# A row recurrence on TensorE: W loaded ahead of x's last eight rows, longer pieces of x, five groups' statistics joined early, and products of zeros while the loads run

## The chip, the cores and the metric

The kernel runs on one NeuronCore of one Trainium2 chip. The metric is the device time of one execution in microseconds; the median of three runs of the kernel before is 1675.72 us.

## The reference, cut to what matters

x has shape (4, 1024, 48, 48) in float32: images, channels, rows, columns. Only the middle tap of W (1024 x 1024) is used.

```python
x = x + conv(group_norm(x), W, b)          # group_norm: 32 channels a group, over all rows
def step(carry, x_row):                    # conv: first down the rows, then up
    new = relu(einsum('oc,ncw->now', Wm, carry) + bb) + x_row
    return new, new
_, ys = scan(step, xs[0], xs[1:])                      # rows 1..47
_, ys2 = scan(step, down[-1], down[:-1], reverse=True) # rows 46..0
```

Each row depends on the one before it, and the first row already needs the mean and the deviation of its channel groups over all 48 rows.

## The kernel before, in words

**Two stages.** The head reads all of x once for the statistics, loads W, and makes row 0 of the normalised input. The main stage is 283 jobs on TensorE, one for each third of a row (16 columns of four images, called a chunk) of 47 rows down and 47 rows up, and one to finish. Every job is 24 matmuls with 512 moving columns: eight blocks of input channels, and for each hi x hi (L549), hi x lo of W (L552) and lo x hi (L554), because W and the row are split in a rounded part (`w_hi`, `st_hi`) and a rest (`w_lo`, `st_lo`). Job j works on chunk j and on the other half of the channels of chunk j-1.

**The head, loads.** x is read in six groups of eight rows, from the bottom up; the last group, `LAST`, holds rows 0 to 7. SP issues every load into two areas of eight rows, `d_ring` and `x_ring`, in turn (L223): four loads for a group, each with two channel tiles, in pieces of 1,536 bytes for each row and partition. From the third group on each waits until VectorE has read what lay at its place. The last group comes as eight loads of one channel tile, in pieces of 768 bytes (L230), and stays in `x_ring`, as the main stage begins with these rows. Then W comes as 16 tiles of 128 x 512 (L235), in pieces of 2,048 bytes, into rows 1 to 7 of `d_ring`.

**The head, statistics.** VectorE runs `bn_stats` (L397) once for each group, channel tile and image: 192 instructions over 384 elements, which write six numbers each into `turn`. In the last group, after the four `bn_stats` of a tile, four `bn_aggr` (L408) join the six groups' 36 numbers of the tile before into mean and variance. When all 32 pairs are there (`moments_ready`), a chain follows: TensorE averages over channel groups (L514), VectorE forms deviations, TensorE averages these (L517), ScalarE takes the root (L341), VectorE refines the reciprocal root (L429 to L437), and `first_normalise` (L442, L445) and `first_split` (ScalarE L334 for hi, VectorE L449 for lo) make the first row for TensorE: first the upper half of chunk 0's channels, then the lower half, then chunk 1, then chunk 2.

**The head, W.** ScalarE rounds the 16 tiles of W (L330) between its steps of the chain. GpSimd subtracts for 13 of the tiles (L274), VectorE for the last three (L463), after chunks 1 and 2 have been normalised and before chunk 2 is split. GpSimd's next work is `normalise` (L285, L287) for the first two chunks of row 1, two operations each.

**The main stage.** VectorE and ScalarE turn a job's result back into channels (L469, L474, L358), ScalarE adds the bias and rectifies (L367), VectorE adds the row (L489), ScalarE rounds (L376) and GpSimd makes the rest (L306). Job j can begin its halves when chunk j-3 has been split.

Of the kernel before, what the change touches and what calls it, by code (L numbers as in the profile page):

```python
# [12 lines left out]
P = 128  # L13
# [19 lines left out]
STAT_CHUNKS = 4  # L33
TC = K // STAT_CHUNKS
# [8 lines left out]
W_POOL = 13  # L43
LAST_PIECES = ((0, 2), (2, 4))
# [30 lines left out]
def build(nc, x_rows, w_t, bias, down_rows, out_rows):  # L75
    with ExitStack() as ctx:
# [31 lines left out]
        bn = turn[:, 0:K * NI * GROUPS * BN_DIM].rearrange("p (c s) -> p c s", c=K * NI)  # L108
        raw_area = d_ring[:, 1:RING, :].rearrange("p r e -> p (r e)")
        w_raw = [raw_area[:, t * HALF:(t + 1) * HALF] for t in range(W_TILES)]  # L110
# [10 lines left out]
        def w_cols(w, o, k):  # L121
            return w[:, k, o * HALF:(o + 1) * HALF]

# [47 lines left out]

        stat_loaded = [[sem(f"stat_loaded{a}_{c}") for c in range(STAT_CHUNKS)] for a in range(2)]
        last_loaded = [sem(f"last_loaded{k}") for k in range(K)]
# [4 lines left out]
        w_lo_rest_ready = sem("w_lo_rest_ready")  # L178
        stats_done = sem("stats_done")
        const_ready = sem("const_ready")  # L180
        bn_step = sem("bn_step")
        moments_ready = sem("moments_ready")
# [30 lines left out]
        def _(sp):  # L213

            for g in range(LAST):
                area = g % 2
                ring = (d_ring, x_ring)[area]
                h0 = H - RING * (g + 1)
                for c in range(STAT_CHUNKS):
                    if g >= 2:  # L220
                        sp.wait_ge(stats_done, (g - 2) * STAT_CHUNKS + c + 1)
                    cols = slice(c * TC * COLS, (c + 1) * TC * COLS)
                    sp.dma_start(ring[:, :, cols],  # L223
                                 x_rows[h0:h0 + RING, :, cols].rearrange("h p e -> p h e")
                                 ).then_inc(stat_loaded[area][c], 16)
            for k in range(K):
                if k % TC == 0:
                    sp.wait_ge(stats_done, (LAST - 2) * STAT_CHUNKS + k // TC + 1)
                cols = slice(k * COLS, (k + 1) * COLS)
                sp.dma_start(x_ring[:, :, cols], x_rows[0:RING, :, cols].rearrange("h p e -> p h e")  # L230
                             ).then_inc(last_loaded[k], 16)
            sp.wait_ge(stats_done, LAST * STAT_CHUNKS)
            for t in range(W_TILES):
                o, k = w_place(t)
                sp.dma_start(w_raw[t], w_t[k, :, o * HALF:(o + 1) * HALF]  # L235
                             ).then_inc(w_loaded[t], 16)
# [87 lines left out]
        def _(act):  # L324
# [13 lines left out]
            for t in range(3):  # L338
# [3 lines left out]
            for t in range(3, K):  # L342
                w_round(t)
            first_split(0, 0, KB, K)
            first_split(1, 0, 0, KB)
            for t in range(K, K + 3):
                w_round(t)
            first_split(2, 1, 0, K)
            for t in range(K + 3, W_TILES):
                w_round(t)  # L350
# [37 lines left out]
        def _(dve):  # L388
            dve.memset(group_avg[:, :], 0.0).then_inc(bn_step, 1)
            dve.wait_ge(bn_step, 1)  # L390
            for q in range(0, P, GN_GROUP):
                dve.memset(group_avg[q:q + GN_GROUP, q:q + GN_GROUP], 1.0 / GN_GROUP)
            dve.memset(eps[:, :], GN_EPS).then_inc(const_ready, 1)

            def channel_stats(ring, g, tiles):
                for i in range(tiles.start * NI, tiles.stop * NI):
                    final = dve.bn_stats(bn[:, i, g * BN_DIM:(g + 1) * BN_DIM], stat_cols(ring, i))  # L397
                return final

            for g in range(LAST):  # L400
                for c in range(STAT_CHUNKS):
                    dve.wait_ge(stat_loaded[g % 2][c], 16 * (g // 2 + 1))
                    channel_stats((d_ring, x_ring)[g % 2], g, range(c * TC, (c + 1) * TC)).then_inc(stats_done, 1)

            def channel_moments(k):
                dve.wait_ge(stats_done, LAST * STAT_CHUNKS + k + 1)
                for i in range(k * NI, (k + 1) * NI):
                    final = dve.bn_aggr(moments[:, i, :], bn[:, i, :])  # L408
                final.then_inc(moments_ready, 1)

            for k in range(K):
                dve.wait_ge(last_loaded[k], 16)
                channel_stats(x_ring, LAST, range(k, k + 1)).then_inc(stats_done, 1)
                if k >= 1:
                    channel_moments(k - 1)
            channel_moments(K - 1)

            dve.wait_ge(mean_summed, 1)
            dve.wait_ge(moments_ready, K)
# [37 lines left out]
            first_normalise(2, 1, 0, K)  # L457
            first_normalise(3, 2, 0, K)
            first_split(2, 1, 0, K)
            for t in range(W_POOL, W_TILES):  # L460
                o, k = w_place(t)
                dve.wait_ge(w_hi_ready, t + 1)
                dve.tensor_tensor(w_cols(w_lo, o, k), w_raw[t], w_cols(w_hi, o, k).bitcast(F32),  # L463
# [120 lines left out]
```

## Time and profile before

| | us |
|---|---|
| median of three runs (1675.72 to 1675.76) | 1675.72 |
| the profiled execution | 1675.48 |
| its span | 1673.7 |
| TensorE busy in the span | 1544.9 |
| from the start to the first matmul of job 0 | 121.35 |

The span runs from the first instruction to the last in the profiled execution; 1.78 us of that execution's own time lie outside it. A row of the timeline gives the start in us, the duration in us, the engine, line, operation, what is written from what, the count of instructions merged into the row and, in brackets, how long the engine had been idle and what ended the idle time. PEld is TensorE's loading of stationary operands, which runs beside its matmuls. Times below are from the start of the span.

### The profile page before, as it was taken

The page shows a single profiled execution, that of the slowest core. Times are in us where ns is not written, and L with a number is a line of the kernel's source. Part 1 is how long each engine was busy: PE and PEld are TensorE (multiplying, and loading weights), DVE is VectorE, ACT ScalarE, POOL GpSimd, SP SyncE. Part 2 cuts the span into 40 slices and gives each one's busy share as a digit, 9 for nine tenths or more (in the row PEclk, how much of TensorE's full clock was granted, in tenths as well). Part 3 has the DMA queues.
Part 4 walks back from the last instruction along what each step waited for, and adds up shares of the span by engine and source line. Part 5 has one row for each costly group of instructions (what it writes and reads, how often), then busy time and mean ns, then how long its engine had stood idle before and what let it go on. Part 6 is the DMA issues. An engine that isn't in the chain of part 4 may idle for free.

```text
span 1673.7 us, 23460 instructions
## 1 busy us (share of the span) xinstructions
PE 1544.9 (92%) x6796; PEld 1273.4 (76%) x6796; DVE 1171.2 (70%) x3360; ACT 1301.2 (78%) x4061; POOL 956.9 (57%) x1093
## 2 busy tenths in 40 slices
PE   0019999999999999999999999999999999999998
PEld 0007888888888888888888888888888888888886
DVE  7997676666666667667666666666766766666666
ACT  0017888888888888888888888888888888888887
POOL 0027766676666676676666555555555555555554
PEclk9999999999999999999999999999999999999999
DMA  9982323232232323232001434343433434343211
GB/s 350 373 280 76 114 76 114 76 114 92 99 106 84 113 77 114 85 105 76 1 1 39 146 138 159 125 170 116 167 137 147 148 136 170 114 170 131 96 58 57
DMA packets 61937, 207.04 MB, mean 124 GB/s; under 512 B 4208, under 2 KB 33136, under 8 KB 61808
## 3 DMA queue, kind: packets, MB, share of 16 engines
q1 hardware_dynamic: 61664, 205.54, 34.5%
q8 instruction: 54, 0.88, 0.2%
q14 instruction: 75, 0.61, 0.1%
q10 hardware_dynamic: 144, 0.00, 0.0%
HBM read 136.32 MB, written 69.21 MB: 123 GB/s over the span
## 4 chain that ended last, share of the span: by engine, by line
PE 90%; DMA 4%; DVE 4%; SPq 1%; ACT 1%; issue 0%; POOL 0%; ACTq 0%; DVEq 0%
PE bank L554 30%; PE bank L549 30%; PE bank L552 30%; DMA x_ring<-x_rows 2%; DMA d_ring<-x_rows 2%; DVE turn L397 1%; SPq L223 1%; DVE turn L474 0%; ACT turn L367 0%; DVE moments L408 0%; DVE d_ring L442 0%; DVE d_ring L445 0%; DVE w_lo L463 0%; DVE st_lo L449 0%; ACT turn L358 0%
## 5 line engine op out<-in xcount | busy, mean ns | idle before, releaser
L549 PE MATMUL bank<-w_hi,st_hi 128*128 128x512 f32 (+1 forms) x2264 | 881.9, 390 | 7.5 <-ACT st_hi L334 6.8
L554 PE MATMUL bank<-w_hi,st_lo 128*128 128x512 f32 (+1 forms) x2264 | 882.0, 390 | 1.9 <-DVE st_lo L449 1.6
L552 PE MATMUL bank<-w_lo,st_hi 128*128 128x512 f32 (+1 forms) x2264 | 881.6, 389 | 0.0
L306 POOL TENSOR_TENSOR st_lo<-d_ring,st_hi 128x256 fp32r<-128x256 f32 x650 | 463.6, 737 | 580.8 <-ACT st_hi L376 580.8
L358 ACT ACTIVATE turn<-turn 32x128 f32<-32x128 f32 x2256 | 696.8, 309 | 72.1 <-DVE turn L469 48.1
L474 DVE STREAM_TRANSPOSE turn<-bank 32x128 f32<-32x128 f32 x2256 | 709.5, 314 | 35.5
L549 PEld LDWEIGHTS bank<-w_hi,st_hi 128*128 128x128 f32 (+1 forms) x2264 | 424.4, 187 | 97.0 <-ACT st_hi L334 7.0
L554 PEld LDWEIGHTS bank<-w_hi,st_lo 128*128 128x128 f32 (+1 forms) x2264 | 424.3, 187 | 93.7 <-DVE st_lo L449 3.3
L552 PEld LDWEIGHTS bank<-w_lo,st_hi 128*128 128x128 f32 (+1 forms) x2264 | 424.5, 187 | 89.6 <-issue 0.6
L367 ACT ACTIVATE turn<-turn,bias_sb 128x128 f32<-128x128 f32 (+1 forms) x1132 | 362.3, 391 | 41.7 <-DVE turn L474 3.9
L376 ACT ACTIVATE st_hi<-d_ring 128x256 fp32r<-128x256 f32 x650 | 237.1, 415 | 138.1 <-DVE d_ring L489 138.1
L489 DVE TENSOR_TENSOR d_ring<-turn,xn 128x256 f32<-128x256 f32 x282 | 107.7, 423 | 199.8 <-ACT turn L367 199.8
L489 DVE TENSOR_TENSOR d_ring<-turn,d_ring 128x256 f32<-128x256 f32 x281 | 106.9, 422 | 197.4 <-ACT turn L367 197.4
L300 POOL TENSOR_TENSOR x_ring<-x_ring,d_ring 128x512 f32<-128x512 f32 x143 | 184.7, 1292 | 7.2 <-DVE d_ring L489 7.2
L469 DVE STREAM_TRANSPOSE turn<-bank 128x256 f32<-128x256 f32 (+1 forms) x283 | 127.3, 450 | 48.3 <-PE bank L554 47.7
L287 POOL TENSOR_TENSOR xn<-xn,gn_rstd 128x512 f32<-128x512 f32 x141 | 150.2, 1065 | 11.1
L285 POOL TENSOR_TENSOR xn<-x_ring,gn_mean 128x512 f32<-128x512 f32 x141 | 150.7, 1069 | 0.0
L514 PE MATMUL bank<-moments,group_avg 128*128 128x32 f32 x2 | 0.6, 396 | 112.5 <-DVE moments L408 112.5
L330 ACT ACTIVATE w_hi<-d_ring 128x512 fp32r<-128x512 f32 x16 | 8.9, 618 | 106.6 <-DMA d_ring<-w_t 106.5
L514 PEld LDWEIGHTS bank<-moments,group_avg 128*128 128x128 f32 x2 | 0.5, 310 | 112.5 <-issue 112.5
L274 POOL TENSOR_TENSOR w_lo<-d_ring,w_hi 128x512 fp32r<-128x512 f32 x13 | 18.6, 1462 | 113.1 <-ACT w_hi L330 113.1
L397 DVE BATCH_NORM_STATS2 turn<-d_ring 128x6 f32<-128x384 f32 x96 | 45.3, 546 | 11.0 <-DMA d_ring<-x_rows 11.0
(31 smaller groups left out, 82.8 us busy)
## 6 DMA issues: line engine op xcount, KB each, us to landing
x_ring<-x_rows SPq DMA_DIRECT2D x88, 768.0 KB, 7.0
out_rows<-x_ring SPq DMA_DIRECT2D x47, 768.0 KB, 4.1
down_rows<-d_ring SPq DMA_DIRECT2D x40, 768.0 KB, 4.1
d_ring<-down_rows SPq DMA_DIRECT2D x40, 768.0 KB, 5.7
d_ring<-x_rows SPq DMA_DIRECT2D x12, 1536.0 KB, 16.2
x_ring<-x_rows SPq DMA_DIRECT2D x8, 1536.0 KB, 16.4
d_ring<-w_t SPq DMA_DIRECT2D x16, 256.0 KB, 7.7
out_rows<-x_ring SPq DMA_DIRECT2D x1, 384.0 KB, 2.3
```

The source lines that it names most:

```text
L285: pool.tensor_tensor(dst, x_chunk(h, c), table(gn_mean), ALU.subtract).then_inc(centred, 1)
L287: pool.tensor_tensor(dst, dst, table(gn_rstd), ALU.mult).then_inc(xn_ready, 1)
L300: pool.tensor_tensor(x_chunk(h, c), x_chunk(h, c), by_image(d_chunk(h, c)), ALU.add).then_inc(out_ready, 1)
L306: final = pool.tensor_tensor(slot(st_lo, at, b * KB, (b + 1) * KB), d_chunk(row_of(i), i % CHUNKS, b * KB, (b + 1) * KB), slot(st_hi, at, ...
L358: final = act.activation(target(j, q, u), source(blocks, q, u), ACT.Copy)
L367: final = act.activation(cols, cols, ACT.Relu, bias=bias_sb[:, k:k + 1])
L376: final = act.activation(slot(st_hi, at, b * KB, (b + 1) * KB), d_chunk(row_of(i), i % CHUNKS, b * KB, (b + 1) * KB), ACT.Copy)
L474: final = dve.transpose(target(j, q, u), source(bank[j % BANKS], q, u))
L489: dve.tensor_tensor(here, product_of(j, i), addend, ALU.add).then_inc(y_ready, 1)
L549: pe.matmul(out, stationary(st_hi, j, k), w_cols(w_hi, o, k), start=(n == 0), stop=False)
L552: pe.matmul(out, stationary(st_hi, j, k), w_cols(w_lo, o, k), start=False, stop=False)
L554: last = pe.matmul(out, stationary(st_lo, j, k), w_cols(w_hi, o, k), start=False, stop=final)
```

## The change

- The loads of a group are now listed in `LOADS`: for the first five groups two loads of four channel tiles each, in pieces of 3,072 bytes; for the last group three loads of two tiles and two loads of one tile.
- Groups 0, 2 and 4 go to `x_ring`, groups 1 and 3 to `d_ring` (before it was the other way round). The last group goes to `x_ring` as before, now waiting for the statistics of group 4.
- W is issued after group 4 and ahead of the last group, once group 3 has been read out of `d_ring`.
- VectorE joins the statistics of the first five groups by 32 `bn_aggr` over 30 numbers each, before the last group, multiplies the variances by their count, and in the last group joins 9 numbers instead of 36 for each channel tile and image.
- ScalarE rounds all of W before the root; GpSimd subtracts for all 16 tiles; VectorE's three subtractions are gone, and it splits chunk 1 before it normalises chunk 2. GpSimd begins `normalise` when both halves of chunk 0 are normalised (`first_row` at 2) and no longer when the scale is ready.
- TensorE multiplies zeros at the start (84 matmuls, after `const_ready`, which now also waits for a memset of zeros), and does eight matmuls of 128 columns in float32 between the second average and the first job.

```diff
-STAT_CHUNKS = 4
-TC = K // STAT_CHUNKS
+LOADS = (((0, 4), (4, 8)),) * LAST + (((0, 2), (2, 4), (4, 6), (6, 7), (7, 8)),)
+EARLY = RING * COLS // NI * LAST
+WARM = 8
-        bn = turn[:, 0:K * NI * GROUPS * BN_DIM].rearrange("p (c s) -> p c s", c=K * NI)
+        bn = turn[:, 0:K * NI * LAST * BN_DIM].rearrange("p (c s) -> p c s", c=K * NI)
+        bn_late = turn[:, K * NI * LAST * BN_DIM:K * NI * (LAST * BN_DIM + BN_DIM + 3)].rearrange("p (c s) -> p c s", c=K * NI)
+        def landing(g):
+            return x_ring if g % 2 == 0 or g == LAST else d_ring
+        def stats_count(g, k1):
+            return sum(len(p) for p in LOADS[:g]) + [b for _, b in LOADS[g]].index(k1) + 1
+        def stats_free(g, k1):
+            older = g - 1 if g == LAST else g - 2
+            return stats_count(older, min(b for _, b in LOADS[older] if b >= k1))
...
+            def load_group(g):
+                ring = landing(g)
+                h0 = H - RING * (g + 1)
+                for n, (k0, k1) in enumerate(LOADS[g]):
+                    if g >= 2:
+                        sp.wait_ge(stats_done, stats_free(g, k1))
+                    cols = slice(k0 * COLS, k1 * COLS)
+                    sp.dma_start(ring[:, :, cols], x_rows[h0:h0 + RING, :, cols].rearrange("h p e -> p h e")
+                                 ).then_inc(stat_loaded[g][n], 16)
             for g in range(LAST):
...
-            sp.wait_ge(stats_done, LAST * STAT_CHUNKS)
+                load_group(g)
+            sp.wait_ge(stats_done, stats_count(LAST - 2, K))
             for t in range(W_TILES):
                 o, k = w_place(t)
+                sp.dma_start(w_raw[t], w_t[k, :, o * HALF:(o + 1) * HALF]).then_inc(w_loaded[t], 16)
+            load_group(LAST)
...
-            for t in range(W_POOL):
+            for t in range(W_TILES):
...
-            pool.wait_ge(gn_ready, 1)
+            pool.wait_ge(first_row, 2)
...
+            dve.memset(bn_late[:, :, BN_DIM:BN_DIM + 1], float(EARLY))
+            dve.wait_ge(stats_done, stats_count(LAST - 1, K))
+            for i in range(K * NI):
+                final = dve.bn_aggr(bn_late[:, i, BN_DIM + 1:BN_DIM + 3], bn[:, i, :])
+            final.then_inc(early_ready, 1)
+            dve.wait_ge(early_ready, 1)
+            early_var = bn_late[:, :, BN_DIM + 2]
+            dve.tensor_scalar(early_var, early_var, float(EARLY), None, ALU.mult).then_inc(early_ready, 1)
+            def channel_moments(n):
+                k0, k1 = LOADS[LAST][n]
+                dve.wait_ge(stats_done, stats_count(LAST, k1))
+                if n == 0:
+                    dve.wait_ge(early_ready, 2)
+                for i in range(k0 * NI, k1 * NI):
+                    final = dve.bn_aggr(moments[:, i, :], bn_late[:, i, :])
                 final.then_inc(moments_ready, 1)
+            for n, (k0, k1) in enumerate(LOADS[LAST]):
+                dve.wait_ge(stat_loaded[LAST][n], 16)
+                channel_stats(LAST, k0, k1).then_inc(stats_done, 1)
+                if n >= 1:
+                    channel_moments(n - 1)
+            channel_moments(len(LOADS[LAST]) - 1)
...
             first_normalise(2, 1, 0, K)
+            first_split(2, 1, 0, K)
             first_normalise(3, 2, 0, K)
-            first_split(2, 1, 0, K)
-            for t in range(W_POOL, W_TILES):
...
             first_split(3, 2, 0, K)
...
             pe.wait_ge(const_ready, 1)
-            pe.wait_ge(moments_ready, K)
+            zeros = st_lo[:, 0, :]
+            for n in range(24):
+                pe.matmul(bank[n % 4][:, 0:zeros.shape[1]], zeros[:, 0:P], zeros, start=True, stop=True)
+            for parts in (2, 4):
+                rows = P // parts
+                for n in range(8 * parts):
+                    at = slice(n % parts * rows, (n % parts + 1) * rows)
+                    pe.matmul(bank[n % parts][:, 0:zeros.shape[1]], zeros[at, 0:P], zeros[at, :], start=True, stop=True)
+            for n in range(12):
+                pe.matmul(bank[n % 4][:, 0:2 * P], zeros[:, 0:P], zeros[:, 0:2 * P], start=True, stop=True)
+            pe.wait_ge(moments_ready, len(LOADS[LAST]))
             pe.matmul(bank[6][:, 0:K * NI], group_avg[:, :], moments[:, :, 0],
...
+            for n in range(WARM):
+                pe.matmul(bank[5][:, 0:P], group_avg[:, :], group_avg[:, :], start=True, stop=True)
```

## Rows read from the trace of the kernel before

**Rows 1.** The page: the span, the chain that ended last, ScalarE's rounding of W.
```profile
span 1673.7 us, 23460 instructions
PE 90%; DMA 4%; DVE 4%; SPq 1%; ACT 1%; issue 0%; POOL 0%; ACTq 0%; DVEq 0%
L330 ACT ACTIVATE w_hi<-d_ring 128x512 fp32r<-128x512 f32 x16 | 8.9, 618 | 106.6 <-DMA d_ring<-w_t 106.5
```

**Rows 2.** Stretches: stretch, length, five engines' busy time (instructions), clock, DMA share, GB/s.
```profile
200.00:1600.00 1400.00, 1400.00 (x6178) 1159.27 (x6177) 959.77 (x2833) 1178.06 (x3690) 856.60 (x987) 1.00 0.31 111
10.00:20.00 10.00, 0.00 (x0) 0.00 (x0) 9.11 (x20) 0.00 (x0) 0.00 (x0) 1.00 1.06 373
98.00:100.00 2.00, 0.00 (x0) 0.00 (x0) 2.00 (x8) 0.00 (x0) 0.00 (x0) 1.00 1.10 329
109.00:111.00 2.00, 0.00 (x0) 0.00 (x0) 2.00 (x6) 1.75 (x3) 1.15 (x1) 1.00 1.06 387
1011.00:1012.00 1.00, 1.00 (x6) 0.84 (x5) 0.96 (x4) 0.96 (x4) 1.00 (x3) 1.00 1.03 430
```

**Rows 3.** The timeline: VectorE's first eight `bn_stats`.
```profile
7.78 3.78 DVE L397 BATCH_NORM_STATS2 turn<-d_ring 128x6 f32<-128x384 f32 x8 [6.15 <-DMA d_ring<-x_rows]
```

**Rows 4.** The chain of waits, end of the statistics: start, us, what.
```profile
88.25 7.45 DVE turn L397 x16
...
108.38 0.74 DVE moments L408 x4
109.12 1.79 DVE turn L397 x4
110.91 1.46 DVE moments L408 x8
```

**Rows 5.** The timeline, from the moments to the first half of chunk 0.
```profile
112.48 0.50 PEld L514 LDWEIGHTS bank<-moments,group_avg 128*128 128x128 f32 x2 [112.48 <-issue]
...
113.65 0.19 DVE L424 TENSOR_TENSOR spread<-spread,moments 128x32 f32<-128x32 f32 x1
...
114.57 0.29 ACT L341 ACTIVATE gn_std<-bank,eps 128x32 f32<-128x32 f32 x1 [3.43 <-PE bank L517]
...
115.45 6.52 POOL L274 TENSOR_TENSOR w_lo<-d_ring,w_hi 128x512 fp32r<-128x512 f32 x5 [1.88 <-ACT w_hi L330]
115.57 1.20 DVE L434 SCALAR_TENSOR_TENSOR delta<-spread,gn_var 128x32 f32<-128x32 f32 x1
...
118.03 1.42 DVE L442 TENSOR_TENSOR d_ring<-x_ring,gn_mean 128x256 f32<-128x256 f32 x1
...
120.88 0.42 ACT L334 ACTIVATE st_hi<-d_ring 128x256 fp32r<-128x256 f32 x1 [3.43 <-DVE d_ring L445]
...
122.29 0.43 DVE L445 TENSOR_TENSOR d_ring<-d_ring,gn_rstd 128x256 f32<-128x256 f32 x1
```

**Rows 6.** The timeline: VectorE and GpSimd while the first jobs run.
```profile
123.55 0.69 DVE L442 TENSOR_TENSOR d_ring<-x_ring,gn_mean 128x512 f32<-128x512 f32 x1
...
124.27 1.65 DVE L445 TENSOR_TENSOR d_ring<-d_ring,gn_rstd 128x512 f32<-128x512 f32 x1
...
132.13 1.50 POOL L285 TENSOR_TENSOR xn<-x_ring,gn_mean 128x512 f32<-128x512 f32 x1
...
137.04 0.43 DVE L469 STREAM_TRANSPOSE turn<-bank 64x256 f32<-64x256 f32 x1
```

**Rows 7.** The timeline, matmuls 1, 11, 27, 85 and 102 of the jobs.
```profile
121.35 0.69 PE L549 MATMUL bank<-w_hi,st_hi 128*64 128x512 f32 x1 [6.82 <-ACT st_hi L334]
...
126.15 0.58 PE L549 MATMUL bank<-w_hi,st_hi 128*64 128x512 f32 x1
...
131.08 0.50 PE L554 MATMUL bank<-w_hi,st_lo 128*128 128x512 f32 x1 [0.67 <-DVE st_lo L449]
...
145.86 0.50 PE L549 MATMUL bank<-w_hi,st_hi 128*128 128x512 f32 x1 [0.68 <-ACT st_hi L376]
...
150.22 0.39 PE L554 MATMUL bank<-w_hi,st_lo 128*128 128x512 f32 x1
```

More of the change, by code:

```diff
@@ L42 @@
 W_TILES = 16
-W_POOL = 13
-LAST_PIECES = ((0, 2), (2, 4))
 XN_AHEAD = 2
@@ L122, in w_cols @@
             return w[:, k, o * HALF:(o + 1) * HALF]
+        raw_area = d_ring[:, 1:RING, :].rearrange("p r e -> p (r e)")
+        w_raw = [raw_area[:, t * HALF:(t + 1) * HALF] for t in range(W_TILES)]
+        def landing(g):
[5 more added lines that the diff above has]
+            return stats_count(older, min(b for _, b in LOADS[older] if b >= k1))
         def stat_cols(ring, i):
@@ L170, in product_of @@
             return channels[j % 2][:, :, half * Q:(half + 1) * Q]
-        stat_loaded = [[sem(f"stat_loaded{a}_{c}") for c in range(STAT_CHUNKS)] for a in range(2)]
-        last_loaded = [sem(f"last_loaded{k}") for k in range(K)]
+        stat_loaded = [[sem(f"stat_loaded{g}_{n}") for n in range(len(LOADS[g]))] for g in range(GROUPS)]
         bias_loaded = sem("bias_loaded")
@@ L181, in build @@
         bn_step = sem("bn_step")
+        early_ready = sem("early_ready")
         moments_ready = sem("moments_ready")
@@ L337, in _ @@
             act.activation(table_probe[:, :], eps[:, 0:1], ACT.Sqrt)
-            for t in range(3):
+            for t in range(W_TILES):
                 w_round(t)
@@ L392, in _, with channel_stats @@
                 dve.memset(group_avg[q:q + GN_GROUP, q:q + GN_GROUP], 1.0 / GN_GROUP)
+            dve.memset(st_lo[:, 0, :].bitcast(F32), 0.0)
             dve.memset(eps[:, :], GN_EPS).then_inc(const_ready, 1)
-            def channel_stats(ring, g, tiles):
-                for i in range(tiles.start * NI, tiles.stop * NI):
-                    final = dve.bn_stats(bn[:, i, g * BN_DIM:(g + 1) * BN_DIM], stat_cols(ring, i))
+            def channel_stats(g, k0, k1):
+                ring = landing(g)
+                for i in range(k0 * NI, k1 * NI):
+                    out = bn[:, i, g * BN_DIM:(g + 1) * BN_DIM] if g < LAST else bn_late[:, i, 0:BN_DIM]
+                    final = dve.bn_stats(out, stat_cols(ring, i))
@@ L398, in channel_stats @@
                 return final
             for g in range(LAST):
[L401 to L408, printed above, removed]
-                final.then_inc(moments_ready, 1)
@@ L411, in _ @@
[L411 to L416, printed above, removed]
+                for n, (k0, k1) in enumerate(LOADS[g]):
+                    dve.wait_ge(stat_loaded[g][n], 16)
+                    channel_stats(g, k0, k1).then_inc(stats_done, 1)
+            dve.memset(bn_late[:, :, BN_DIM:BN_DIM + 1], float(EARLY))
@@ new lines, in _ @@
+            dve.wait_ge(stats_done, stats_count(LAST - 1, K))
[10 more added lines that the diff above has]
+                    dve.wait_ge(early_ready, 2)
+                for i in range(k0 * NI, k1 * NI):
+                    final = dve.bn_aggr(moments[:, i, :], bn_late[:, i, :])
+                final.then_inc(moments_ready, 1)
@@ L518, in _ @@
                       start=True, stop=True).then_inc(var_summed, 1)
-            def wait_w(ready, rest, o, k):
-                t = w_order(o, k)
-                if rest is None or t < W_POOL:
-                    pe.wait_ge(ready, t + 1)
-                else:
-                    pe.wait_ge(rest, t - W_POOL + 1)
+            for n in range(WARM):
+                pe.matmul(bank[5][:, 0:P], group_avg[:, :], group_avg[:, :], start=True, stop=True)
             def wait_split(ready, first, j, n):
```

38 lines of the change are left out of this document (4 added, 34 removed).

## The prediction

> **What bounds the kernel now.** I read the page first, for the span and the chain that ended last: 90% of it is TensorE, and the rest is the head [rows 1]. Then the stretches: from 200 to 1600 us TensorE is busy all the time, 6,178 matmuls in 1,400 us, one every 0.2266 us [rows 2]. The change leaves these matmuls alone, so it can only move the moment from which they run without a gap. Third, the timeline from 0 to 150 us for the head. Two marks are enough. T0 is the end of the last `bn_aggr`: 110.91 + 1.46 = 112.37 us [rows 4]. Matmul 102 of the jobs (counted in the timeline, 24 to a job) starts at 150.22 us, and no later one shows a wait [rows 7]. At full pace 101 matmuls take 101 x 0.2266 = 22.89 us, so the stream is as late as if it had begun at 127.33, which is 14.96 us after T0. I call this the lag. The time changes by (shift of T0) + (change of the lag).
>
> The lag consists of 8.98 us from T0 to the first matmul at 121.35 and of 5.98 us lost afterwards: the first ten matmuls took 4.80 us up to 126.15 in place of 2.27, some 0.43 us apiece, TensorE's lower level of 1.2 GHz, after it had been idle for 6.82 us, though the clock column shows 1.00 there [rows 2, 7]; three waits for splits cost about 0.9, 0.5 and 1.3 us (the first and the last are at 131.08 and 145.86 [rows 7]); and 0.8 us is a pace of some 0.23 us in this stretch.
>
> **T0: the transfers.** Before, the first five groups are bound by the transfers: VectorE takes 3.78 us for a load and then idles until the next, at 373 GB/s with pieces of 1,536 bytes [rows 2, 3]. A load of 8 x 128 x 1,536 bytes is 1.573 MB, 4.22 us. The rate goes with the piece: 768 bytes 329, 1,536 bytes 373, 2,048 bytes (W) 387 GB/s [rows 2]. Per piece on one of 16 queues: 768 x 16 / 329 = 37.4 ns, 65.9 ns, 84.7 ns. That is a line with 0.0368 ns a byte and 9.3 ns fixed. For 3,072 bytes it gives 122.4 ns, 402 GB/s. It isn't shown before, so both ends: 373 (no gain at all) and 430, which rows of 6,144 bytes reach in the main stage [rows 2]. I take 402: it lies between measured lengths, and the line meets three of them.
>
> The first data move at about 2.9 us (VectorE starts at 7.78, less 4.22 for the load, less about 0.6 from data to start [rows 3]). Five groups are 31.46 MB: 78.3 us at 402, up to 81.2. W, 4.19 MB at 387, takes 10.8, up to 92.1. The last group's loads of two tiles take 4.22 each and those of one tile 0.786 MB / 329 = 2.39. So VectorE can begin the five pieces at 96.9, 101.1, 105.3, 107.7 and 110.1 us. The queue stays fed: SP may issue W once group 3 is read, at about 73.6, when some 8 us of group 4 are still to come, and the last group's places are read by 89.3.
>
> **T0: VectorE.** Sixteen `bn_stats` take 7.45 us [rows 4], under the 7.83 us of a load of 3.146 MB, so VectorE keeps up. Group 4 is read by 81.8 + 7.5 = 89.3. The 32 early `bn_aggr` cost at most 32 x 0.185 (0.74 / 4 [rows 4]) = 5.9 us, so with the multiplication they end at about 95.6, 1.3 us ahead of the first piece: hidden. Without that cover they would cost up to 6 us. A GpSimd operation beside the memset and the multiplication could hold each for up to 1.2 us [rows 5], which would make the first piece up to 0.4 us late; I take 0.
>
> In the last group VectorE is the bound, no longer the transfers. Eight `bn_stats` take 3.58 (2 x 1.79), and behind every piece but the first come the `bn_aggr` of the piece before. Their price over 9 numbers is not shown. Above, it is 0.185 us each, as over 36; below, 0.046, if it goes wholly with the numbers (9 of 36), which would put T0 at +1.2. From 32 to 256 numbers a partition an operation grows from 0.19 to 0.43 us [rows 5], 1.07 ns a number, by which 27 fewer would save only 0.03. I take 0.13, nearer to this row. Then: piece 2 from 101.1 to 104.7, eight joins 1.04 to 105.8; piece 3 to 109.4 and 110.4; piece 4 (1.79) to 112.2 and 113.2; piece 5 to 115.0, four and four joins to 116.1. T0 is 116.2, which is 3.9 later than before. With 0.10 it is 115.2 (+2.8), with 0.185 it is 118.0 (+5.6).
>
> **The lag: to the first matmul.** ScalarE's 16 roundings (8.9 us [rows 1]) and GpSimd's 16 subtractions (1.24 to 1.30 each [rows 5], 20 us from about 83) end by 103, beside the statistics. So nothing of GpSimd lies beside VectorE's chain. That is what the four operations on the path pay for today: an operation of 128x32 took 1.20 us where one with no GpSimd beside it took 0.19; 128x256 took 1.42 where one took 0.43 [rows 5]. Four such (L434, L437, L442, L445) give back 2 x 0.98 + 2 x 0.97 = 3.9 us: the first half is ready at T0 + 5.1. The two bounds are 0 and 4.0; the operations stand in the rows in both states, so I take 3.9.
>
> The eight float32 matmuls run in the gap that ScalarE and VectorE leave. Two loads of weights took 0.50 in one average [rows 5], and at the lower clock 128 columns in four passes are 0.43 us, so eight are 3.4 us, from T0 + 2.0 to 5.5: 0.3 us too long. In exchange TensorE isn't idle for 6.8 us ahead of job 0. Before, the pace rose 4.8 us after the first matmul; counted from the first of the eight it rises at about T0 + 6.8, so some four of the jobs' matmuls are slow in place of ten.
>
> **The lag: first jobs.** Third matmul: VectorE normalises two halves and splits the first, done at T0 + 6.0; two slow matmuls from 5.5 end at 6.3. Two more slow ones add 0.3: the stream stands at T0 + 6.3 - 0.45 + 0.3 = 6.2. GpSimd's four operations of `normalise` (1.50 each [rows 6]) now start at T0 + 5.5 and lie beside VectorE's splits and chunk 1, with 1.65 for 128x512 in place of 0.69 [rows 6]. Chunk 1 is normalised at about 10.7, its hi is there at 11.4 and its lo at 12.5. Job 1 comes at 6.2 + 5.4 = 11.6 and wants lo at 12.1: 0.4 us. Then the waits end: VectorE's three subtractions of W are gone, `turn_blocks` of job 0 begins at T0 + 16 (before: 137.04 [rows 6], T0 + 24.7), and matmul 85, which waited until 8.8 us after that, is wanted at T0 + 25.7 and has its operand at 24.8. With 0.5 for the slower pace the lag is 6.2 + 0.4 + 0.5 = 7.1 us, between 6.2 (chunk 1 unhindered) and 8.1 (below).
>
> The zeros run from about 2 us for less than 35 us, and TensorE's next work is at 116: by the idle stretch of 6.82 us that was followed by slow matmuls [rows 7], nothing is left of them then. Price 0, and the memset ahead of them lies in VectorE's idle 6.15 us [rows 3]. `first_row` as GpSimd's release holds nothing back that a job wants before T0 + 20.
>
> **Sum.** +3.9 (T0) - 7.9 (lag, 14.96 to 7.1) = -4.0 us. On the profiled execution (span 1673.7 and 1.78 around it, 1675.48): 1671.5. Its own time is 0.24 below the median of the runs, so a median nearer to 1671.7 is as possible.
>
> On the transfers a rule speaks against the change. The Trainium skill, "DMA: Bandwidth & Descriptors", section "Bandwidth", says that for transfers between HBM and SBUF the HBM side binds at about 358 GB/s for a core. By that, longer pieces bring nothing, and the time would be that of the first rival. The measured 373, 387 and 430 are above this figure, so I leave it a small chance.
>
> **Rivals.**
> 1. *The transfers end last, and it gets slower.* If the pieces of 3,072 bytes move at 373 GB/s, five groups end at 87.2, W at 98.1, and the pieces of the last group can begin at 102.9, 107.1, 111.3, 113.7 and 116.1. VectorE ends at 122.1: T0 +9.8, in all +1.9, 1677.4 us. It speaks for it that W now stands wholly ahead of the last byte of x (10.8 us), where before it ran beside the chain. The point from which it decides: five groups in more than 82.3 us, that is under 382 GB/s. Against it is the line through three lengths.
> 2. *Joins of 9 numbers cost what those of 36 do.* T0 +5.6, in all -2.3: 1673.2. For it: the price of short operations is mostly fixed.
> 3. *The pace stays low, or chunk 1 comes late.* If TensorE's clock rises only 4.8 us after the first matmul of the jobs, the stream stands at T0 + 7.6 and with the pace at 8.1: -3.0, 1672.5. Against it: the eight matmuls follow the averages without a break.
> 4. *All goes well:* joins of 0.10, lag 6.2: 2.8 - 8.8 = -6.0, 1669.5.
>
> **How the numbers follow.** Forecast 0.52, with a range of its own of 1670.3 to 1672.6; rival 1 0.12; rival 2 0.13; rival 3 0.13; rival 4 0.10. What this kernel's measurement can tell from no change is about 0.2%, 3.35 us: faster is below 1672.4, slower above 1679.1. Faster: nearly all of the forecast, rival 4 and half of rival 3, 0.65. Same: rival 2, the rest of 3, and most of rival 1, 0.30. Slower: transfers at under 366 GB/s, 0.05. The range of 1669.0 to 1675.5 leaves out rival 1 and little else.
>
> **What would show it.** The stretch 10 to 80 us at about 402 GB/s (under 382: rival 1); the last group's first `bn_stats` at 97; the `bn_aggr` over 9 numbers at about 0.13 us; T0 at 116; L434 and L437 at some 0.2 us; the first matmul 5.1 to 5.6 us after T0; job 1 with one short wait and none at matmul 85; matmul 102 at T0 + 30. Wrong it would be made by a wait of VectorE for transfers in the last two pieces, or by a lag above 9.

## The result, and the profile after

The changed kernel takes 1669.83 us in the median of seven runs (1669.38 to 1670.83), the kernel before 1675.72 (1675.64 to 1675.99): ratio 0.9965, 95% interval 0.9954 to 0.9977. It is faster by 5.9 us. The forecast was 1671.5 with a range of 1669.0 to 1675.5, so the sign and the range held and the gain was nearly half as large again as forecast. The profiled execution is the slowest of the seven: 1670.83 us, 4.65 less than the profiled one of before, with a span of 1669.0.

The stretches of the kernel after (columns as in [rows 2]): the rate of the loads of x, the loads of W with the last group behind them, the end of the loads, the first jobs and the main stage.
```profile
20.00:30.00 10.00, 0.00 (x0) 0.00 (x0) 9.63 (x22) 0.00 (x0) 0.00 (x0) 0.50 1.03 402
80.00:90.00 10.00, 0.00 (x0) 0.00 (x0) 9.58 (x21) 6.25 (x10) 5.96 (x5) 0.50 1.05 388
109.00:110.00 1.00, 0.00 (x0) 0.00 (x0) 1.00 (x4) 0.00 (x0) 0.00 (x0) 0.50 0.13 38
120.00:125.00 5.00, 5.00 (x19) 3.52 (x19) 4.75 (x8) 0.83 (x2) 3.40 (x3) 0.59 0.00 0
200.00:1600.00 1400.00, 1400.00 (x6178) 1159.27 (x6177) 959.61 (x2834) 1177.98 (x3691) 856.57 (x986) 1.00 0.31 110
```
Pieces of 3,072 bytes move at 402 GB/s where those of 1,536 moved at 373, the main stage has the same 6,178 matmuls and on the other engines the same instructions within one, and the last byte of x arrives at about 109.

The timeline of VectorE in the kernel after, against [rows 3 and 5]: a late load, the early joins and the multiplication, the last group, the chain.
```profile
35.62 7.45 DVE L403 BATCH_NORM_STATS2 turn<-d_ring 128x6 f32<-128x384 f32 x16 [1.33 <-DMA d_ring<-x_rows]
43.45 7.45 DVE L403 BATCH_NORM_STATS2 turn<-x_ring 128x6 f32<-128x384 f32 x16 [0.38 <-DMA x_ring<-x_rows]
...
90.14 4.91 DVE L414 BATCH_NORM_AGGREGATE turn<-turn 128x2 f32<-128x30 f32 x32
95.08 1.31 DVE L418 TENSOR_SCALAR turn<-turn 128x32 f32<-128x32 f32 x1
98.63 3.78 DVE L403 BATCH_NORM_STATS2 turn<-x_ring 128x6 f32<-128x384 f32 x8 [2.24 <-DMA x_ring<-x_rows]
102.85 3.78 DVE L403 BATCH_NORM_STATS2 turn<-x_ring 128x6 f32<-128x384 f32 x8 [0.44 <-DMA x_ring<-x_rows]
106.54 0.66 DVE L426 BATCH_NORM_AGGREGATE moments<-turn 128x2 f32<-128x9 f32 x8
107.12 3.74 DVE L403 BATCH_NORM_STATS2 turn<-x_ring 128x6 f32<-128x384 f32 x8
...
113.74 1.90 DVE L403 BATCH_NORM_STATS2 turn<-x_ring 128x6 f32<-128x384 f32 x4
115.56 0.66 DVE L426 BATCH_NORM_AGGREGATE moments<-turn 128x2 f32<-128x9 f32 x8
...
119.31 0.19 DVE L452 SCALAR_TENSOR_TENSOR delta<-spread,gn_var 128x32 f32<-128x32 f32 x1
...
119.77 0.42 DVE L460 TENSOR_TENSOR d_ring<-x_ring,gn_mean 128x256 f32<-128x256 f32 x1
...
122.91 1.54 DVE L460 TENSOR_TENSOR d_ring<-x_ring,gn_mean 128x512 f32<-128x512 f32 x1
...
126.61 0.77 DVE L467 TENSOR_TENSOR st_lo<-d_ring,st_hi 128x512 fp32r<-128x512 f32 x1 [0.70 <-ACT st_hi L343]
```
T0, the end of the last join, is 115.56 + 0.66 = 116.22, 3.85 us later than in [rows 4]. Behind the 98.63 row VectorE has no idle time of over half a microsecond up to T0: it is the bound of the last group. The two operations of the chain that took 1.20 and 1.42 in [rows 5] take 0.19 and 0.42.

TensorE in the kernel after: the zeros, the eight float32 matmuls, the jobs' matmuls 1, 6, 7, 25, 85 and 102 (against [rows 7]).
```profile
2.16 7.83 PE L528 MATMUL bank<-st_lo 128*128 128x448 f32 x24 [2.16 <-DVE eps L397]
...
13.57 1.69 PE L535 MATMUL bank<-st_lo 128*128 128x256 f32 x12
...
118.09 3.76 PE L544 MATMUL bank<-group_avg 128*128 128x128 f32 x16
121.50 0.77 PE L568 MATMUL bank<-w_hi,st_hi 128*64 128x512 f32 x1
...
123.78 0.55 PE L573 MATMUL bank<-w_hi,st_lo 128*64 128x512 f32 x1
124.17 0.39 PE L568 MATMUL bank<-w_hi,st_hi 128*64 128x512 f32 x1
...
128.30 0.39 PE L568 MATMUL bank<-w_hi,st_hi 128*128 128x512 f32 x1
...
141.90 0.39 PE L568 MATMUL bank<-w_hi,st_hi 128*128 128x512 f32 x1
...
145.76 0.39 PE L573 MATMUL bank<-w_hi,st_lo 128*128 128x512 f32 x1
```
None of these rows carries a wait in brackets but the first, and none of the first 102 matmuls of the jobs does: they run from 121.50 on without a gap. Matmul 102 starts at 145.76 in place of 150.22; less 22.89 that is 122.87, a lag of 6.65 us in place of 14.96. Together +3.85 and -8.3 are -4.5 of the 4.65 us.

**The two numbers in every trace.** T0, the lag and their sum, read in the same way, for all kernels. The last column is the profiled execution's own time less the sum. In all 14 it is 1547.6 to 1548.2, so what lies behind matmul 102 differs by 0.6 us at most, and a kernel here is described by its T0 and its lag. A matmul is called slow where it holds TensorE for some 0.43 us and not 0.23; one that is partly slow (0.3 us or more) is counted too.

| kernel | T0 | lag | sum | slow matmuls of the jobs | own time | time less sum |
|---|---|---|---|---|---|---|
| before | 112.36 | 14.97 | 127.33 | 10 | 1675.48 | 1548.15 |
| after | 116.22 | 6.65 | 122.87 | 6 | 1670.83 | 1547.96 |
| e1_again | 116.07 | 6.67 | 122.74 | 6 | 1670.72 | 1547.98 |
| e2_no_zeros | 116.21 | 5.82 | 122.03 | 1 | 1670.02 | 1547.99 |
| e3_no_warm | 116.08 | 7.70 | 123.78 | 13 | 1671.84 | 1548.06 |
| e4_short_pieces | 122.13 | 6.26 | 128.39 | 4 | 1676.36 | 1547.97 |
| e5_w_last | 112.15 | 15.61 | 127.76 | 16 | 1675.78 | 1548.02 |
| e6_joins_late | 119.24 | 5.48 | 124.72 | 1 | 1672.33 | 1547.61 |
| e7_pool_early | 120.92 | 11.29 | 132.21 | 14 | 1680.17 | 1547.96 |
| e8_zeros_late | 116.13 | 5.01 | 121.14 | 0 | 1669.11 | 1547.97 |
| e9_mult_act | 116.28 | 5.79 | 122.07 | 2 | 1669.97 | 1547.90 |
| e10_inter_act | 114.89 | 6.05 | 120.94 | 3 | 1668.70 | 1547.76 |
| e11_inter_all | 114.54 | 5.19 | 119.73 | 3 | 1667.64 | 1547.91 |
| e12_before_long | 110.85 | 14.93 | 125.78 | 15 | 1674.00 | 1548.22 |

### The profile page after: what moved, and what is told of

Its sections match the earlier page's. It is cut to its first block, busy times and chain, and to the rows that moved or that the text cites. A ratio compares the mean times of both kernels' runs of the same rounds, so it can differ in the third digit from the quotient of the medians.

```text
span 1669.0 us, 23682 instructions
## 1 busy us (share of the span) xinstructions
PE 1558.7 (93%) x6896; PEld 1288.2 (77%) x6896; DVE 1161.1 (70%) x3392; ACT 1302.7 (78%) x4061; POOL 957.4 (57%) x1096
## 4 chain that ended last, share of the span: by engine, by line
PE 93%; DMA 4%; DVE 2%; SPq 1%; issue 0%; ACT 0%; ACTq 0%
PE bank L571 31%; PE bank L573 31%; PE bank L568 31%; DMA d_ring<-x_rows 3%; DVE turn L403 2%; DMA x_ring<-x_rows 1%; SPq L244 1%; SPq L236 0%; PE bank L544 0%; DVE moments L426 0%; DVE turn L487 0%; ACT turn L370 0%; PE bank L537 0%; PE bank L540 0%; DVE x_ring L519 0%
## 5 line engine op out<-in xcount | busy, mean ns | idle before, releaser
L403 DVE BATCH_NORM_STATS2 turn<-x_ring 128x6 f32<-128x384 f32 x128 | 59.8, 543 | 13.7 <-DMA x_ring<-x_rows 13.7
```

## The experiments

All edits but the last are to the changed kernel. Medians of it in this study were 1669.83 and, in the repetition, 1670.72. The level of 1670.3 between them is what the others are held against. The two medians of one kernel lie 0.9 us apart, half of that to either side of the level, so half a microsecond is the least that can be told, and a difference of about 1 us leans on its trace as well.

**e1: the same kernel again**, no edit.

> The changed kernel unchanged, for a second trace and more times. Its seven runs spread over 1.45 us (1669.38 to 1670.83), those of the kernel before over 0.35, and the profiled one is the slowest of them. Theory A: the moment at which TensorE's clock rises in the first jobs differs from run to run; in the trace at hand it rose at about 124.0, after six slow matmuls of the jobs. Then this trace shows T0 (the end of the last join) again at 116.2 within 0.3 and the lag between 5.5 and 6.7 us. Rival B: one load comes late in some runs; in the trace at hand VectorE idled 1.33 us ahead of the fourth load instead of 0.38. Then that extra 0.95 us is gone or elsewhere, T0 is 115.3, and the lag is 6.65 again. Median 1669.8 within 0.5 under both.

Median 1670.72 (1669.86 to 1673.86), 0.9 us above the one expected. Neither theory is borne out: T0 is 116.07, the lag 6.67 and the count of slow matmuls 6, all as in the first trace, and the late load is there again (0.68 us of idle time instead of 0.38). This trace does not explain the spread; the following ones bear on it (below).

**e2: no zeros.**
```diff
-            zeros = st_lo[:, 0, :]
-            for n in range(24):
...
-                pe.matmul(bank[n % 4][:, 0:2 * P], zeros[:, 0:P], zeros[:, 0:2 * P], start=True, stop=True)
```


> The 84 products of zeros at the start are left out, nothing else. Theory: they end at 15.3 us, 101 us ahead of TensorE's next work, so nothing changes: the same time as the changed kernel within 0.5 us, T0 116.2, the first job's matmul at T0 + 5.3, slow at first. Rival: they are what lets the clock rise sooner in the first jobs (or what makes the times spread); then the time is 0.6 to 1.5 us longer and the lag 7.3 to 8.

Median 1670.18 (1670.01 to 1671.19): no difference. The theory holds: the zeros at the start are worth nothing. What was not foreseen: here only the first of the jobs' matmuls is slow, with the same averages and float32 matmuls ahead of it. The missing zeros are not the reason: e6 and e9 have them, and show one and two slow matmuls. So the clock's rise falls at another moment in one execution than in another.

**e3: no float32 matmuls ahead of job 0.**
```diff
-WARM = 8
+WARM = 0
```


> The eight float32 matmuls ahead of job 0 are left out (WARM = 0). Theory: the first matmul comes 0.2 us sooner (T0 + 5.1), but the clock then rises some 4.8 us after it as in the kernel before, so about ten matmuls of the jobs take 0.43 us in place of six, and a wait for st_lo is back ahead of the third: lag 7.3 to 7.9 in place of 6.65, time +0.6 to +1.2 us against the changed kernel. Rival: these eight do nothing, the lag is 6.5 to 6.7 and the time the same.

Median 1671.63, +1.3 us; lag 7.70 with 13 slow matmuls, the first matmul 4.94 us after T0. The theory holds, the price just above its range; only the wait for `st_lo` did not come back.

**e4: short pieces.**
```diff
-LOADS = (((0, 4), (4, 8)),) * LAST + (((0, 2), (2, 4), (4, 6), (6, 7), (7, 8)),)
+LOADS = (((0, 2), (2, 4), (4, 6), (6, 8)),) * LAST + (((0, 2), (2, 4), (4, 6), (6, 7), (7, 8)),)
```


> The first five groups again in four loads of two channel tiles each, pieces of 1,536 bytes, all else as in the changed kernel. Theory: 373 in place of 402 GB/s, the five groups end 6.0 us later, and as VectorE is the bound only from the last group's first piece on, all of it arrives: T0 at 122.2, lag 6.65, time +6.0 us (1675.8), which is the kernel before again. Rival: VectorE hides a part, because it starts 3.4 us sooner with a smaller first load: time +2 to +4 us.

Median 1676.36, +6.1 us: ratio to the kernel before 1.0003 (0.9994 to 1.0012). A stretch and a row of this kernel, to be held against 402 GB/s and 98.63 above:
```profile
60.00:70.00 10.00, 0.00 (x0) 0.00 (x0) 9.12 (x20) 0.00 (x0) 0.00 (x0) 0.50 1.06 373
```
```profile
104.55 3.78 DVE L403 BATCH_NORM_STATS2 turn<-x_ring 128x6 f32<-128x384 f32 x8 [5.99 <-DMA x_ring<-x_rows]
```
Without the longer pieces the whole rest of the change brings nothing. Rival 1 had the right mechanism for a rate that did not occur: it put T0 at 122.1, and here it is 122.13. The time is 1.0 us under its 1677.4, and its T0 too is right by the two errors that cancel (below): it had the first load of the last group at 102.9, not 104.55.

**e5: W behind the last group.**
```diff
+            load_group(LAST)
             sp.wait_ge(stats_done, stats_count(LAST - 2, K))
             for t in range(W_TILES):
...
-            load_group(LAST)
```


> As the changed kernel, but W is issued behind x's last eight rows, as before. Theory: x has landed some 10.8 us sooner, so the last group is bound by VectorE from the moment it has joined the five groups: about 90.1 + 6.3 = 96.4 (or 95, as GpSimd has no work then), 17.6 us to T0 = 112.8. W lands until 111, GpSimd's 16 subtractions run from 101 to 121, beside the chain, so four operations on the path take 1.2 to 1.4 us again (+3.9 us of lag, 10.5). In all T0 -3.4, lag +3.9: +0.5 us against the changed kernel. Rival: the loads of W ahead of x's rows are worth the most, because job 0 and 1 wait for w_lo: the lag is 13 or more and the time +3 us. Other rival: the order costs more than it brings, time -2 us.

Median 1675.58, +5.3 us against a forecast of +0.5. T0 was near its forecast (112.15 against 112.8), the lag was not: 15.61 against 10.5. The first rival had the lag's size (13 or more) but not its reason: no matmul of these jobs waits for `w_lo`, the only waits are for `st_hi` and `st_lo`. The chain of this kernel, VectorE and GpSimd:
```profile
113.10 1.08 DVE L440 TENSOR_TENSOR spread<-delta 128x32 f32<-128x32 f32 x1
114.21 1.19 DVE L442 TENSOR_TENSOR spread<-spread,moments 128x32 f32<-128x32 f32 x1
...
117.88 1.19 DVE L452 SCALAR_TENSOR_TENSOR delta<-spread,gn_var 128x32 f32<-128x32 f32 x1
```
```profile
104.27 20.01 POOL L283 TENSOR_TENSOR w_lo<-d_ring,w_hi 128x512 fp32r<-128x512 f32 x16 [103.83 <-ACT w_hi L339]
```
I had priced four operations beside GpSimd, as in the kernel before. There ScalarE stopped rounding W until it had taken the root, so GpSimd stood still for 1.88 us at the first part of the chain [rows 5]; with all roundings first, GpSimd works through all of it and seven operations on the way to the first half pay, not four (the first matmul comes 11.50 us after T0 in place of 8.99). So ScalarE's new order is no gain without the new order of the loads; the new order of the loads without ScalarE's was not run.

**e6: all joins in the last group.**
```diff
-            dve.memset(bn_late[:, :, BN_DIM:BN_DIM + 1], float(EARLY))
...
-                final = dve.bn_aggr(moments[:, i, :], bn_late[:, i, :])
+                final = dve.bn_aggr(moments[:, i, :], bn[:, i, :])
```


> All six groups are joined in the last group from 36 numbers each, as before; no early joins, no memset, no multiplication. Theory: VectorE is the bound in the last group, so 32 joins cost 0.185 us each in place of 0.073: +3.6 us, less the 0.3 that the last one's end is nearer; T0 at 119.7, time +3.5 us. Rival: the transfers are the bound there, since the pieces of the last group come in intervals of 4.2 and 2.4 us: time +1.1 at most (only the last eight joins count).

Median 1672.37, +2.1 us; T0 119.24, +3.0. VectorE is the bound in the last group, not the transfers, though the price is less than the forecast of +3.5: in this trace the first of its loads was read 0.5 us sooner, which takes so much off T0, and only one matmul was slow (lag 5.48), which takes 1.2 us off the rest.

**e7: GpSimd released at gn_ready.**
```diff
-            pool.wait_ge(first_row, 2)
+            pool.wait_ge(gn_ready, 1)
```


> GpSimd waits for gn_ready and no longer for the two halves of chunk 0. Theory: its normalise (1.1 to 1.5 us each) starts beside VectorE's first_normalise, and VectorE's four operations of 128x256 take 1.2 to 1.4 us in place of 0.42 where they meet: the first half is ready 1.5 to 2 us later, GpSimd is done 2 us sooner, so chunk 1 is split sooner: lag +1.2 to +2.0, time +1.2 to +2.0 us. Rival: the eight matmuls ahead of job 0 and the slow clock cover it: time +0 to +0.5.

Median 1674.39, +4.1 us, more than twice what was expected. The third matmul of job 0 in this kernel and its neighbours:
```profile
126.87 0.40 PE L571 MATMUL bank<-w_lo,st_hi 128*64 128x512 f32 x1
129.73 0.69 PE L573 MATMUL bank<-w_hi,st_lo 128*64 128x512 f32 x1 [2.47 <-DVE st_lo L467]
130.22 0.63 PE L568 MATMUL bank<-w_hi,st_hi 128*64 128x512 f32 x1
```
The first pair came 0.28 us apart, the clock was up; in the wait of 2.47 us it fell, and the following ones come 0.43 apart. Two stretches of this kernel inside that wait (columns as in [rows 2]) show it in the clock column:
```profile
127.30:128.90 1.60, 0.00 (x0) 0.00 (x0) 1.58 (x2) 0.39 (x1) 1.52 (x2) 1.00 0.00 0
129.00:129.70 0.70, 0.00 (x0) 0.00 (x0) 0.70 (x2) 0.00 (x0) 0.39 (x1) 0.50 0.00 0
```
The delay is paid twice in this execution. Its lag is 11.29; the median execution has no trace, and if its T0 is the usual 116.2 its lag is about 10.2, so how much the clock adds there stays open. Holding GpSimd back until `first_row` is 2, which stands in no term of the forecast's sum, is worth 4 us to the changed kernel.

Its profiled execution took 1680.17 us, 5.8 above the median, and shows where such strays come from. VectorE's multiplication of 32 numbers and GpSimd's subtractions in this trace:
```profile
95.35 8.62 DVE L418 TENSOR_SCALAR turn<-turn 128x32 f32<-128x32 f32 x1
103.89 7.44 DVE L403 BATCH_NORM_STATS2 turn<-x_ring 128x6 f32<-128x384 f32 x16
```
```profile
84.29 19.63 POOL L283 TENSOR_TENSOR w_lo<-d_ring,w_hi 128x512 fp32r<-128x512 f32 x16 [83.85 <-ACT w_hi L339]
```
It ends when GpSimd's last subtraction ends (84.29 + 19.63 = 103.92): it waited for some seven of them, one behind the other, where in the trace of the kernel after it waited for one (1.31) and in e5, with GpSimd idle, for none (0.20). T0 is 120.92.

**e8: the zeros late.**
```diff
-            for n in range(24):
+            pe.wait_ge(stats_done, stats_count(LAST, 6))
+            for n in range(14):
                 pe.matmul(bank[n % 4][:, 0:zeros.shape[1]], zeros[:, 0:P], zeros, start=True, stop=True)
-            for parts in (2, 4):
...
```


> Instead of 84 products of zeros at the start, 14 of 448 columns once the third piece of the last group has been read (about 110.9 us), so that TensorE works from there to the averages. Theory: the clock has risen by the first job or in the eight matmuls, so the jobs' six slow matmuls (0.43 in place of 0.23) are gone: the stream stands at T0 + 5.2, waits then for st_lo and for chunk 1: lag 6.65 - 1.2 + 0.4, time -0.4 to -1.2 us. Rival: the gaps of the chain (two of 0.7 us and one of 0.6) lower the clock again, or chunk 1 is then the bound: time the same within 0.3.

Median 1669.20, -1.1 us; lag 5.01, no slow matmul. TensorE in this kernel, the zeros and the eight:
```profile
110.92 4.37 PE L529 MATMUL bank<-st_lo 128*128 128x448 f32 x14 [110.92 <-DVE turn L403]
...
117.56 2.03 PE L538 MATMUL bank<-group_avg 128*128 128x128 f32 x16
120.60 0.45 PE L562 MATMUL bank<-w_hi,st_hi 128*64 128x512 f32 x1 [1.01 <-ACT st_hi L343]
```
The eight take 2.03 us in place of 3.76, and the first job begins 4.47 us after T0 in place of 5.28: the averages are faster too, and TensorE waits for the operand and no longer the other way round.

**e9: the multiplication on ScalarE**, behind its last rounding.
```diff
-            dve.wait_ge(early_ready, 1)
-            early_var = bn_late[:, :, BN_DIM + 2]
-            dve.tensor_scalar(early_var, early_var, float(EARLY), None, ALU.mult).then_inc(early_ready, 1)
+            act.wait_ge(early_ready, 1)
+            early_var = bn_late[:, :, BN_DIM + 2]
+            act.activation(early_var, early_var, ACT.Copy, scale=float(EARLY)).then_inc(early_ready, 1)
```


> The multiplication of the early variances by their count is done by ScalarE behind its 16 roundings, and no longer by VectorE beside GpSimd's subtractions; all else as in the changed kernel. In the traces so far this one operation of 128x32 took 1.31 us with GpSimd beside it, and 8.62 us in the one of GpSimd released by gn_ready, whose T0 is 4.7 us later; single executions of several variants were 3 to 6 us above their median. Theory: these are the same thing, VectorE waiting for several of GpSimd's operations in a row. Then the median stays within 0.5 us of the changed kernel's (the transfers leave VectorE 2.3 us idle there) and no execution is more than 1.5 us above it. Rival: the stray executions have another cause (a load, the clock) and one of some ten is again 3 us or more above.

Median 1669.97 (1669.40 to 1670.48). No stray in five executions says little by itself. Over all kernels: where the multiplication stands beside GpSimd with 2.3 us of slack behind it (after, e1, e2, e3, e7, e8), 5 of 46 executions are 3 us or more above their median; where it doesn't, or the slack is 6 us (e4, e5, e6, e9, e10, e11, and e12, which has none), 0 of 59. These two groups were formed after the times were known, and e9 alone has too few executions to tell. Together with the trace of e7 I take the cause as shown for that execution (4.7 of its 5.8 us are in T0) and as likely, but not shown, for the other four.

**e10: W and the last group interleaved**, with the multiplication on ScalarE as in e9, here behind the sixth rounding.
```diff
             for t in range(W_TILES):
+                if t == 6:
+                    load_group(LAST, (0, 1))
+                if t == 10:
+                    load_group(LAST, (2,))
                 o, k = w_place(t)
                 sp.dma_start(w_raw[t], w_t[k, :, o * HALF:(o + 1) * HALF]).then_inc(w_loaded[t], 16)
-            load_group(LAST)
+            load_group(LAST, (3, 4))
```


> W and the last group's loads interleaved: six tiles of W, the first two loads of the last group, four tiles, its third load, six tiles, its last two loads; the multiplication on ScalarE (behind the sixth rounding). Theory: in the last group VectorE ends at 116.2 since it can't begin before the first of its loads lands at 98.6; now it begins at 95.1, and ends with the last load, which lands at about 111.8: T0 = 111.8 + 1.8 + 0.6 = 114.2, lag unchanged (GpSimd has subtracted by about 111): time -1.7 to -2.2 us against the changed kernel. Rival: GpSimd is late with W, lies beside the chain again and the lag grows by as much as T0 falls: time within 0.5 us.

Median 1668.66, -1.6 us, just short of the range expected; T0 114.89 where 114.2 was expected, the lag 6.05, within what it varies by. VectorE in this kernel:
```profile
95.39 7.39 DVE L413 BATCH_NORM_STATS2 turn<-x_ring 128x6 f32<-128x384 f32 x16
...
109.98 1.94 DVE L413 BATCH_NORM_STATS2 turn<-x_ring 128x6 f32<-128x384 f32 x4 [2.08 <-DMA x_ring<-x_rows]
```
It begins 3.2 us sooner and now waits 2.08 us for the fourth of x's last five loads: the transfers are the bound again.

**e11: both, e10 and e8** (with 18 products of zeros).

> As the interleaved one, and 18 products of zeros from the moment at which the last group's third load has been read, in place of the 84 at the start. Theory: both gains add: T0 114.2 and lag 5.0, time -2.4 to -3.4 us against the changed kernel's median (about 1667). Rival: with T0 sooner, chunk 1 or the clock's rise is the bound and only -2 us come.

Median 1667.37 (1666.82 to 1668.32), ratio to the kernel before 0.9950 (0.9938 to 0.9963): 8.4 us faster than before, 2.5 to 3.4 us faster than the change. T0 114.54, lag 5.19. The gains add, within the noise, though three slow matmuls are back; this is the fastest kernel of the study.

**e12: long pieces alone, in the kernel before.**
```diff
-STAT_CHUNKS = 4
+STAT_CHUNKS = 2
```


> One part alone: the kernel before with the first five groups in two loads of four channel tiles each (pieces of 3,072 bytes), order of W, joins, roundings and subtractions as before. Theory: the loads bring 6.0 us, but VectorE, bound by its own 20.4 us in the last group, is ready for it at 90.0 in place of 91.9: T0 110.4, lag 15 as before, time -1.9 us against the kernel before (1673.8). Rival: the whole 6 us arrive, because W lands 6 us sooner and the waits for w_lo and the subtractions beside the chain shrink: 1670.

Median 1673.52 (1673.17 to 1674.00), -2.2 us, ratio 0.9986 (0.9977 to 0.9995). T0 110.85, lag 14.93, the lag of before. The theory holds: alone, the pieces are worth 2.2 us, and in the changed kernel, where VectorE waits for transfers ahead of the last group, 6.1 (e4).

## Why the prediction was right, and where only by luck

- **The decomposition** into T0 and lag held: +3.9 forecast, +3.85 measured; lag 7.1 forecast, 6.65 measured.
- **The rate of 3,072-byte pieces**, from a line through three lengths: 402, measured 401 to 402. By the Trainium skill's "DMA: Bandwidth & Descriptors", section "Bandwidth", HBM binds at about 358 GB/s for a core; this case's traces show more at every length from 1,536 bytes on (373, 387 and 402), so the rule doesn't describe this kernel's loads.
- **T0 was right by two errors that cancel.** The first load of the last group was forecast at 96.9 and came at 98.63. The bytes moved on time (the rate falls off at 109, as computed), but VectorE got its loads later behind the last byte: 0.95 us were lost ahead of the fourth load, from 0.3 to 0.95 in all traces from after to e12, and some 0.9 more while W was loaded. The first of these losses stood in the trace of before, smaller: 0.78 us of idle time ahead of the seventh load in place of 0.44. The forecast had no term for either. That one of the 16 engines runs behind the others would look like this; no row here shows it, and it stays open. Against it stood the join over 9 numbers: priced at 0.13, measured 0.66 us for eight, 0.073 from one to the next. The step that failed is "nearer to this row": I judged a join by VectorE's elementwise operations, while the joins themselves, over 36 numbers (0.185), 30 (4.91 / 32 = 0.153) and 9 (0.073), show a price that goes mostly with the numbers: some 0.004 us a number and 0.04 besides. Only the first of the three was on record at the forecast. 32 x 0.057 = 1.8 us, as much as the loads were late.
- **The chain without GpSimd:** the four operations gave back 3.9 as forecast; the first matmul came 5.28 us after T0 (5.1 to 5.6 forecast), a little late because of the eight float32 matmuls.
- **First jobs.** Forecast: a wait of 0.4 for chunk 1, and a slower pace for 0.5. Neither came. Chunk 1's lo was there at 126.61 + 0.77 = 127.38, ahead of job 1's first matmul (128.30), since operations beside GpSimd took 1.05 to 1.54 us and not 1.65. In their place six slow matmuls cost 1.3 us, where the forecast had four: it had the clock rise at T0 + 6.8, and the 0.59 of the stretch from 120 to 125 puts the rise at 124.1, T0 + 7.9. The pace after it (21.59 us for 95 matmuls) is the full one. So the lag, too, came out near its forecast in part by errors that cancel.
- **The other 1.2 us between profile and median** (-4.65 and -5.9) are not a step of the sum: the median execution lies 1.0 us under the profiled one. Traces with the same averages and float32 matmuls ahead of job 0 (after, e1, e2, e4, e6, e9, e10) have between 1 and 6 slow matmuls and lags of 5.5 to 6.7. With e8, where none is slow, the lag is 5.0. So the moment of the clock's rise carries a spread of about 1 us. That the profile of the changed kernel was at the slow end of it is my reading and not shown: the only second trace of this kernel (e1) has six slow matmuls as well, and is the median of its own seven runs. The Trainium skill, "TensorE: Matmul & The Clock Gate", Part 1, says that the number of slow matmuls at the start differs from run to run of the same kernel. The two traces of the same kernel do not show it (6 and 6); those of kernels that differ in other places do (1 to 6).
- **Zeros:** costed at nothing, worth nothing (e2). **Edits costed at nothing that were not:** GpSimd's later release. In the sum it was hidden in the assumption that nothing of GpSimd lies beside the chain, and the sentence on `first_row` priced only what the release holds back; e7 shows 4 us for it alone.

**Parts of the gain, each taken away from the changed kernel:** long pieces 6.1 us, W ahead of the last rows 5.3, GpSimd's later release 4.1, early joins 2.1, the eight matmuls 1.3, the zeros 0. They add to 19 where the whole is worth 5.9: the parts are not independent. Part of the reason can be read from the table: W's 10.8 us of loads now stand ahead of x's last byte, and 4.1 us of them arrive at T0 (116.22 against 112.15 in e5), which the other parts first have to pay back. That this accounts for the rest is argued and not measured.

## What to carry to other kernels

Reduce a long kernel to the stage that differs and two marks in it; if the rest is the same, every variant is then two subtractions, and even two errors that cancel become visible. A transfer put ahead of another costs the second one's consumer what that consumer's own work does not cover (here 4.1 of W's 10.8 us), so look for what had been running beside the thing that it frees, and for an order that feeds the bounding engine sooner (e10). Look for what a second engine does beside a short chain of VectorE's: here a wait that held GpSimd off it was worth 4 us, and no job waited for what it held back. A preparation of TensorE's clock was worth something directly ahead of the first real matmul (1.3 us in e3, 1.1 in e8) and nothing 101 us ahead of it (e2).

## What the hardware showed that I had not expected

- **A one-input VectorE operation of 32 numbers a partition waited 8.62 us for GpSimd** (e7), and 1.31 in most traces, while `bn_stats` and `bn_aggr` beside the same subtractions took their usual time. The Trainium skill, "SBUF — State Buffer", section "Who interferes with whom", has such an operation contend when it is in a two-port mode, and the loser blocked until the other's instruction is done. The traces agree that it waits, though no row shows the mode. The 1.31 us of most traces fit one subtraction (19.63 / 16 = 1.23); the 8.62 do not fit the second part, since GpSimd went through some seven subtractions first.
- **The clock column can read 1.00 at the lower level, as long as no change is on record.** In [rows 2] it is 1.00 while TensorE stands idle before its first work, and matmuls 0.43 us apart follow [rows 7]. With the zeros, a change is on record and the column says 0.50 from 20 us on; without them (e2) the same idle stretch says 1.00 again. The spacing of the matmuls (0.43 or 0.23) tells the level.
- **A wait of 2.47 us was enough to lower the clock** (e7): it fell inside the wait. In e11 TensorE stood idle for 2.27 us between the zeros and the averages, and three slow matmuls of the jobs came back; in e8 gaps of 0.90, 0.73 and 1.01 us left the clock up. Stretches of e11, the idle time, the averages and the eight float32 matmuls (columns as in [rows 2]):
```profile
112.40:114.50 2.10, 0.00 (x0) 0.00 (x0) 2.10 (x12) 0.00 (x0) 0.00 (x0) 1.00 0.00 0
114.60:116.70 2.10, 1.37 (x10) 1.26 (x11) 0.80 (x5) 0.29 (x1) 0.00 (x0) 1.00 0.00 0
116.90:118.90 2.00, 2.00 (x10) 1.78 (x9) 1.83 (x9) 0.36 (x1) 0.00 (x0) 0.50 0.00 0
```
The clock was still up when TensorE went on, and fell some 2 us later, while it worked. That the idle time ahead caused this is likely and not shown.
